# Store waits carried over a stage boundary, and one weight load placed before another, in a fused attention and mixture-of-experts kernel

## What was changed

At the first boundary the waits for the stores of q, k and v leave the end of `conv_inputs`. They stand instead in `conv_attention`: on SyncE as its first instruction, on GpSimd after the first of the three constants (`ones`, which is now filled first), and on VectorE after its wait for the constants. TensorE waits for one constant where it waited for three (the branch of large scores still waits for three). The store semaphores are allocated outside the blocks and are not cleared.

At the second boundary the first expert's w1 is loaded by SyncE in `token_stage`, behind its last other load, into `loads`, a tile that first holds the token stage's attention chunks and later is the experts' staging tile. In `experts` VectorE then splits w1 of expert 0 before the first rows (`split_xt(0)`) and no longer after them.

```diff
@@ conv_inputs, sync
             sp.wait_ge(first_in, (4 + 4 + 1) * 16)
             sp.wait_ge(margins_in, 2 * 16)
-            for s in range(2):
-                sp.wait_ge(stored[s], CHUNKS // 2 * SLOT_STORES)
-                sp.wait_ge(tok_stored[s], CHUNKS // 2 * 16)
@@ conv_attention
+        def wait_stores(engine):
+            for i in range(2):
+                engine.wait_ge(stored[i], B * NC // 2 * 5 * 16)
+                engine.wait_ge(tok_stored[i], B * NC // 2 * 16)
+
         @block.sync
         def _(sp):
+            wait_stores(sp)
             for counter in o_stored:
                 sp.sem_inc(counter, 1)
             sp.sem_inc(kv_in[0], 5 * 16)
...
             pool.sem_inc(scaled, 1)
+            nc.gpsimd.memset(ones[:], 1.0).then_inc(consts_set, 1)
+            wait_stores(pool)
             nc.gpsimd.memset(minus[:], -1.0).then_inc(consts_set, 1)
-            nc.gpsimd.memset(ones[:], 1.0).then_inc(consts_set, 1)
             nc.gpsimd.memset(diag[:], 0.0).then_inc(consts_set, 1)
...
             dve.wait_ge(consts_in, 3 * 16)
             dve.wait_ge(consts_set, 3)
+            wait_stores(dve)
...
-            pe.wait_ge(consts_set, 3)
+            pe.wait_ge(consts_set, 1)
...
             def attend_shifted():
+                pe.wait_ge(consts_set, 3)
@@ token_stage
-        a_in = sb("fa", [P, LOADS, KT, W])
+        a_in = loads[:].rearrange("p (l k n) -> p l k n", l=LOADS, k=KT)
...
             assert fills == FILLS
+            sp.wait_ge(proj_mm, CHUNKS)
+            sp.dma_start(loads[:, 0:KT * w1.shape[2]].rearrange("p (k f) -> p k f", k=KT), w1[0:1].rearrange("a (k p) f -> p (a k) f", p=P)
+                         ).then_inc(w1_first_in, 16)
@@ experts
-        whole = sb("ewhole", [P, KT * F])
+        whole = loads[:, 0:KT * F]
...
             def load_w1(expert, e):
                 one = bass.ds(expert, 1)
-                sp.dma_start(w1_in_sb, w1[one].rearrange("a (k p) f -> p (a k) f", p=P)).then_inc(w1_in, 16)
+                if expert:
+                    sp.dma_start(w1_in_sb, w1[one].rearrange("a (k p) f -> p (a k) f", p=P)).then_inc(w1_in, 16)
...
             def split_w1(expert, e):
-                dve.wait_ge(w1_in, (expert + 1) * 16)
+                dve.wait_ge(w1_first_in, 16)
...
+            split_w1(0, 0)
             split_xt(0)
-            split_w1(0, 0)
             split_w2(0, 0)
             each_pair(dve, two_experts)
```

More of the change, by code:

```diff
@@ L52, in then, with conv_inputs @@
         self.engine.wait_ge(self.sem, self.base + self.n)
-def conv_inputs(nc, x, w_qkv, b_qkv, group_mean, head_sum, eye, qh, ql, kh, kl, v_img, v_tok, small_scores,
+def conv_inputs(nc, x, w_qkv, b_qkv, group_mean, head_sum, eye, qh, ql, kh, kl, v_img, v_tok, small_scores, stored, tok_stored,
                 k_first, v_first, q_first):
@@ L150, in conv_inputs @@
         margins_in = sem("c_margins_in")
-        stored = [sem(f"c_stored{i}") for i in range(2)]
-        tok_stored = [sem(f"c_tok_stored{i}") for i in range(2)]
         block = ctx.enter_context(nc.Block(no_gpsimd_drain=True))
@@ L447, in load_values, with conv_attention @@
                     ).then_inc(loaded, 16)
-def conv_attention(nc, spent, k_first, v_first, q_first, qh, ql, kh, kl, v_img, v_tok, w_pe, b_pe, eye, small_scores, attn):
+def conv_attention(nc, spent, stored, tok_stored, k_first, v_first, q_first, qh, ql, kh, kl, v_img, v_tok, w_pe, b_pe, eye, small_scores, attn):
     with ExitStack() as ctx:
@@ L504, in conv_attention @@
         q_sb = [q_first, sb("aq", [P, HG, QW], F32R)]
+        ones = sb("aones", [P, HD])
         probs = sb("aprobs", [P, RING * HG, QW])
@@ L511, in conv_attention @@
         minus = sb("aminus", [P, P])
-        ones = sb("aones", [P, HD])
         rden = sb("arden", [P, QW])
@@ L923, in token_stage @@
 def token_stage(nc, spent, attn, x, w_proj, bp_cols, eye, w_key, temperature, bias, near_masks, gate_w, gate_b_row, capacity, rank, base,
-                trash_place, prefix, token_ids, near_only, t2, slots, results, to_slot, weight):
+                trash_place, prefix, token_ids, near_only, t2, slots, results, to_slot, weight, loads, w1, w1_first_in):
     with ExitStack() as ctx:
@@ L2243, in _, with experts @@
             pool.wait_ge(scattered, TT * 16)
-def experts(nc, slots, spare_rows, w1, b1_cols, w2, b2, eye, capacity, results, weight, all_finite):
+def experts(nc, loads, w1_first_in, slots, spare_rows, w1, b1_cols, w2, b2, eye, capacity, results, weight, all_finite):
     with ExitStack() as ctx:
@@ L2266, in experts @@
         PARTS = ((HI, HI), (HI, LO), (LO, HI))
-        whole = sb("ewhole", [P, KT * F])
-        w1_in_sb = whole[:].rearrange("p (k f) -> p k f", k=KT)
-        w2_in_sb = whole[:].rearrange("p (f c) -> p f c", f=FT)
+        whole = loads[:, 0:KT * F]
+        w1_in_sb = whole.rearrange("p (k f) -> p k f", k=KT)
+        w2_in_sb = whole.rearrange("p (f c) -> p f c", f=FT)
         w1_sb = sb("ew1", [P, 2, 2, KT, F], F32R)
@@ L2286, in experts @@
         finite = sb("efinite", [R, 1])
-        weight_noughts = sb("eweight_noughts", [P, TT])
+        weight_noughts = loads[:, KT * F:KT * F + TT]
         weight_total = sb("eweight_total", [P, 1])
@@ L2402, in high_w1 @@
                 dve.wait_ge(hid_mm, (expert - 1) * RT * FT)
-                dve.wait_ge(w1_in, (expert + 1) * 16)
+                dve.wait_ge(w1_in, expert * 16)
                 nc.vector.tensor_copy(w1_sb[:, e, HI], w1_in_sb).then_inc(w_high, 1)
@@ L2468, in _ @@
             nc.vector.tensor_scalar(finite[:], total[:], 0.0, None, ALU.is_equal).then_inc(finite_done, 1)
-            st.then(nc.vector.tensor_scalar(weight_noughts[:], weight[:], 0.0, None, ALU.mult))
-            st.then(nc.vector.reduce_sum(weight_total[:], weight_noughts[:], AX.X))
+            st.then(nc.vector.tensor_scalar(weight_noughts, weight[:], 0.0, None, ALU.mult))
+            st.then(nc.vector.reduce_sum(weight_total[:], weight_noughts, AX.X))
             nc.vector.tensor_scalar(weight_finite[:], weight_total[:], 0.0, None, ALU.is_equal).then_inc(finite_done, 1)
@@ L2711 @@
     attn = scratch("attn", (BG, P, N))
+    stored = [nc.alloc_semaphore(f"c_stored{i}") for i in range(2)]
+    tok_stored = [nc.alloc_semaphore(f"c_tok_stored{i}") for i in range(2)]
     with nc.sbuf_tensor("k_first", [P, HG, N], F32R) as k_first, nc.sbuf_tensor("v_first", [P, NT, P], F32) as v_first, \
             nc.sbuf_tensor("q_first", [P, HG, QW], F32R) as q_first:
-        spent = conv_inputs(nc, ap["x"], ap["w_qkv"], ap["b_qkv"], ap["group_mean"], ap["head_sum"], ap["eye"], qh, ql, kh, kl, v_img, v_tok, small_scores,
+        spent = conv_inputs(nc, ap["x"], ap["w_qkv"], ap["b_qkv"], ap["group_mean"], ap["head_sum"], ap["eye"], qh, ql, kh, kl, v_img, v_tok, small_scores, stored, tok_stored,
                     k_first, v_first, q_first)
-        spent = conv_attention(nc, spent, k_first, v_first, q_first, qh, ql, kh, kl, v_img, v_tok, ap["w_pe"], ap["b_pe"], ap["eye"], small_scores, attn)
+        spent = conv_attention(nc, spent, stored, tok_stored, k_first, v_first, q_first, qh, ql, kh, kl, v_img, v_tok, ap["w_pe"], ap["b_pe"], ap["eye"], small_scores, attn)
     out = nc.dram_tensor("out_0", (B, CH, N), F32, kind="ExternalOutput").ap()
@@ L2721 @@
     weight = nc.alloc_sbuf_tensor("weight", [P, TT], F32)
+    loads = nc.alloc_sbuf_tensor("loads", [P, 3 * KT * W], F32)
+    w1_first_in = nc.alloc_semaphore("w1_first_in")
     t2 = nc.alloc_sbuf_tensor("t2", [P, TT, CH], F32)
@@ L2726 @@
                 ap["near_masks"], ap["gate_w"], ap["gate_b"], capacity, ap["rank"], ap["base"], ap["trash_place"], ap["prefix"],
-                ap["token_ids"], near_only, t2, slots, results, to_slot, weight)
+                ap["token_ids"], near_only, t2, slots, results, to_slot, weight, loads, ap["w1"], w1_first_in)
     near = nc.values_load(near_only[0:1, 0:1], min_val=0, max_val=1)
@@ L2736 @@
                 scatter_tokens(nc, xn2, to_slot, slots, near_only)
-    experts(nc, slots, ap["spare_rows"], ap["w1"], ap["b1_cols"], ap["w2"], ap["b2"], ap["eye"], capacity, results, weight, all_finite)
+    experts(nc, loads, w1_first_in, slots, ap["spare_rows"], ap["w1"], ap["b1_cols"], ap["w2"], ap["b2"], ap["eye"], capacity, results, weight, all_finite)
     combine(nc, results, weight, t2, ap["eye"], all_finite, out)
```

## The program it belongs to

```python
# x: (4, 256, 48, 48) float32; 8 heads of 32; 8 experts of 256 -> 1024 -> 256
# layer 0
v = group_norm(x)
qk, v4 = conv1x1(v, w_qk, b_qk), conv1x1(v, w_v, b_v)
attn = softmax(q @ k * SCALE)                  # 2304 tokens per image, all pairs
x = x + conv1x1(attn @ v + dwconv3x3(v4), w_proj, b_proj)
# layer 1, on tokens t = x as (4, 2304, 256)
t = t + windowed_attention(layer_norm(t), K)   # window of 24 tokens
logits = layer_norm(t) @ gate_w + gate_b       # 9216 tokens, each goes to its best expert
buf[expert, place] = token                     # capacity 1440 per expert
hmid = relu(buf @ w1[e] + b1[e])               # 256 -> 1024
ybuf = hmid @ w2[e] + b2[e]                    # 1024 -> 256
t = t + ybuf[expert, place] * gate_probability
```

## Where the time went without the edit

| | before |
|---|---|
| median of 3 runs | 2876.44 us (2869.53 to 2882.14) |
| the profiled execution: its own time, and its span | 2878.45 us, 2876.7 us |
| busy: PE, DVE, ACT, POOL | 2679.3, 2280.2, 1674.0, 524.7 us |
| mean granted TensorE clock | 0.958 |

### One profiled run, no edit

How to read it: one execution, slowest core, us unless ns; L and a number is a source line. 1 busy time by engine, 2 the same in 40 slices (tenths; PEclk the granted TensorE clock), 3 DMA queues, 4 the chain that set the end, 5 groups by cost and what they waited for, 6 DMA issues and landing times. The chain is left out here.

```text
span 2876.7 us, 48238 instructions
## 1 busy us (share of the span) xinstructions
PE 2679.3 (93%) x17373; PEld 1687.1 (59%) x17373; DVE 2280.2 (79%) x3132; ACT 1674.0 (58%) x1883; POOL 524.7 (18%) x342
## 2 busy tenths in 40 slices
PE   6876999999999999999999998799998699999994
PEld 6775444444444444444444444476665599999993
DVE  6653899998999989999999998466766587778864
ACT  4554888887888878888888886344442122222222
POOL 2332011111011111111111111112234122211210
PEclk9998999999999999999999999898997799999995
DMA  6896231431523314224224110754332322322218
GB/s 240 298 294 229 55 89 43 91 75 23 109 57 76 89 44 98 68 51 87 69 55 89 43 43 25 244 182 124 113 110 66 98 77 77 90 79 74 76 39 265
DMA packets 185439, 298.77 MB, mean 104 GB/s; under 512 B 21080, under 2 KB 156448, under 8 KB 181088
## 3 DMA queue, kind: packets, MB, share of 16 engines
q1 hardware_dynamic: 170591, 264.48, 33.9%
q0 software_dynamic: 8064, 21.54, 2.4%
q10 hardware_dynamic: 6528, 9.44, 0.9%
HBM read 166.95 MB, written 119.02 MB: 99 GB/s over the span
## 5 line engine op out<-in xcount | busy, mean ns | idle before, releaser
L751 ACT ACTIVATE aprobs<-ass 128x1440 f32<-128x1440 f32 (+1 forms) x960 | 1217.3, 1322 | 299.4 <-PE ass L811 296.0
L682 DVE TENSOR_TENSOR asums<-asums,aprobs 128x1920 f32<-128x1920 f32 (+1 forms) x400 | 875.9, 2244 | 57.7 <-ACT aprobs L751 57.6
L2387 ACT ACTIVATE erelu<-eph,eb 128x480 f32<-128x480 f32 x192 | 127.0, 661 | 431.9 <-PE eph L2496 425.2
L626 POOL TENSOR_TENSOR ao<-ao,arden 128x480 f32<-128x480 f32 (+1 forms) x40 | 108.0, 2700 | 1303.6 <-DVE arden L688 1303.6
L825 PE MATMUL aso<-aprobs,v_first 128*32 128x480 f32 (+1 forms) x2880 | 329.4, 560 | 0.0
L825 PE MATMUL aso<-aprobs,av 128*32 128x480 f32 (+1 forms) x2880 | 328.0, 558 | 0.0
L2509 PE MATMUL epy<-ew,ehid 128*120 128x256 f32 x2304 | 275.6, 280 | 0.2 <-DVE ehid L2399 0.2
L2509 PEld LDWEIGHTS epy<-ew,ehid 128*120 128x120 f32 x2304 | 271.2, 182 | 0.4 <-DVE ehid L2399 0.4
L2496 PE MATMUL eph<-ext,ew 128*128 128x480 f32 x1152 | 258.1, 383 | 6.8 <-issue 6.2
L2496 PEld LDWEIGHTS eph<-ext,ew 128*128 128x128 f32 x1152 | 216.6, 190 | 41.4 <-issue 6.6
L811 PE MATMUL ass<-q_first,k_first 128*128 128x480 f32 (+1 forms) x864 | 219.9, 386 | 21.3 <-issue 17.6
(11 more groups left out here) (207 smaller groups left out, 3157.9 us busy)
## 6 DMA issues: line engine op xcount, KB each, us to landing
ewhole<-w SPq DMA_DIRECT2D x16, 1024.0 KB, 6.5
slots<-fzeros SPq DMA_DIRECT2D x30, 396.0 KB, 5.2
ex<-slots SPq DMA_DIRECT2D x24, 495.0 KB, 5.0
cx<-x SPq DMA_DIRECT2D x12, 768.0 KB, 7.3
qh<-chi SPq DMA_DIRECT2D x24, 384.0 KB, 3.3
kh<-chi SPq DMA_DIRECT2D x24, 384.0 KB, 4.0
ql<-clo SPq DMA_DIRECT2D x24, 384.0 KB, 4.3
kl<-clo SPq DMA_DIRECT2D x24, 384.0 KB, 4.6
```

What stands on the lines that cost most here:

```text
L626: nc.gpsimd.tensor_tensor(o_sb[:, i, 0:w], o_sb[:, i, 0:w], rden[:, 0:w], ALU.mult).then_inc(scaled, 1)
L682: nc.vector.tensor_tensor(total, first, probs[:, slot:slot + HG, 0:w], ALU.add).then_inc(add_done, 1)
L751: nc.scalar.activation(probs[:, slot:slot + end - t, 0:w], ps_s[:, t % BANKS:t % BANKS + end - t, 0:w], ACT.Exp, scale=SCALE).then_inc(exp ...
L2387: nc.scalar.activation(relu[:, f % 2], ps_h[f % 4][:, 0:RW], ACT.Relu, bias=b1_sb[:, e, f:f + 1]).then_inc(relu_done, 1)
```

## Forecast, written ahead of the run

TensorE was taken to bound the kernel, standing still at two block boundaries and busy almost throughout behind both. Gains of 5 and 3.7 us, together about 9, gave 2867.5 us, range 2859 to 2876.

## On the chip

New time over old: 0.9968, so close to no change.

| | before | after |
|---|---|---|
| median | 2874.2 us (2868.01 to 2886.21, 20 runs) | 2863.15 us (2856.9 to 2873.02, 20 runs) |
| ratio | | 0.9968, 95% interval 0.9959 to 0.9978 |
| the profiled execution: span | 2876.7 us | 2868.8 us |
| busy: PE, DVE, ACT, POOL | 2679.3, 2280.2, 1674.0, 524.7 us | 2685.7, 2280.4, 1673.9, 526.8 us |
| mean granted TensorE clock | 0.958 | 0.958 |

The 20 times of the changed kernel lie in two groups, 11 from 2856.90 to 2863.65 us and 9 from 2868.75 to 2873.02, so its median stands at the edge of the first; the profiled execution, 2870.56 us, is of the second.

A forecast was written before the change was run, and what follows sets the result against it.

The forecast's parts named there:

- first boundary: Start of the attention block: first matmul at about 265.2 instead of 270.3, a gain of 5 us.
- second boundary: Start of the experts' block: early w1 lets matmuls start sooner and w2 land sooner; counted at 3.7 us.
- the flight of the last stores: Start of attention: GpSimd's semaphore clears no longer wait out the stores' 4.2 us or more; worth about 3.3 us.
- two constants that TensorE no longer awaits: Start of attention: TensorE's first matmul no longer waits for the two later constants; worth 1.9 us, less a little.
- SyncE's announcement of the first queries: Start of attention: still comes only once the stores are in, near 264, so TensorE can't start before that.
- The start of the first hidden tile: Experts' block: w1 is split while the rows arrive, so the first matmuls come 3.5 us sooner.
- the sooner w2: Experts' block: w2 lands about 9 us sooner and hidden splits don't wait for it, but not all 9 comes through.
- The ground: Experts' first hidden tile: TensorE's own matmuls, partly at the lower clock, set the pace, limiting the gain from w2.
- The way to no gain: Token stage: the early 1 MB load delays token rows by up to 6.2 us, first boundary gives only 4: 2878.

## Review

### Why the prediction was right

The forecast was 2867.5 us, 9 less than before; measured were 2863.15 against 2874.2 us, 9.2 less by the ratio (0.9968, 0.9959 to 0.9978). The main cause is that TensorE gets going sooner in two places: 5.1 us at the attention's first matmul, and 5.9 us from the experts' first load to their second tile, of which 3.7 are a sooner first matmul. Kernels with one half of the change alone came out 6.0 us (2.6 to 9.8) and 8.0 us (4.3 to 11.5) under the kernel before. Their sum, 14, is more than the whole, and the intervals are too wide to divide the 9.2; the division rests on the stretches of the traces.

The first boundary was put at 5 us: 3.3 for the flight of the last stores, 1.9 less a little for two constants that TensorE no longer awaits. From the last stores' issue to the first matmul the traces give 11.92 us before and 6.81 after, 5.1 less. GpSimd's first constant comes 3.3 us sooner after that issue (5.53 us against 8.86), and TensorE follows it by 1.28 instead of 3.06 us. The claim that SyncE's announcement of the first queries would also keep TensorE from starting before 264 was sound, but by these times it didn't bind: SyncE issued its first load at 263.86, and TensorE started at 264.87, 1.16 us after the end of the one constant that it awaits, as it started 1.16 us after the end of the third one before. The Trainium skill, in "DMA: Bandwidth & Descriptors", section "Rules for kernel authors", advises to issue a transfer early, compute, and wait on its semaphore late; the 3.3 us agree with it.

The second boundary was put at 3.7 us and gave 5.9, the term that was mis-sized. The start of the first hidden tile was counted well: 3.5 us by the prediction, 3.7 by the traces (10.4 us after the block's first load in the mean of three kernels with the change, 14.1 in three without). Behind that start the sooner w2 was given 0.2 us, on the ground that TensorE's own matmuls, partly at the lower clock, would set the pace. It gave 2.2: the stretch from the first hidden matmul to the second tile takes 26.4 us in the mean of the three kernels without it, 24.15 in the three with it.

The ground was half right. With the change TensorE's matmuls do set the pace: it passes the first tile's 48 without a wait, in 12.1 to 12.4 us. But the pace read from the kernel before (36 matmuls in 10.89 us) was no constant. In the first 6 us the granted clock was 0.50 there and 0.70 to 0.74 in the three traces with the change. That sooner rise pays only because a wait behind it is gone too. A hidden tile goes through four PSUM banks, TensorE's output buffers; the 37th matmul needs ScalarE's third activation, that one needs the first hidden split, and on VectorE this split stands behind the split of w2. So the third activation was through 10.8 to 11.4 us after the first hidden matmul without the change, and 6.7 to 7.9 with it. With only the store waits changed the clock was 0.70 as well and the 36 matmuls took 9.73 us, but TensorE then stood still for 1.16 us until that activation was through. With w2 alone held back, at a clock of 0.75, it stood still for 2.61 us, the 12 matmuls behind that took 4.25 us at 0.64 instead of 2.90 at 1.00, and the stretch took 28.4. At the clock of 0.50 the wait that a sooner w2 can take away was 0.55 us in the kernel before, so without the sooner clock the term might have come out nearer to the 0.2 predicted; no run shows it. Nor does any show why the clock rose sooner. In the four traces with w1 split before the rows TensorE stood still for 2.70 us before the first hidden matmul and the clock was 0.70 to 0.75; in the three without it that was 6.21 us, and the clock 0.50, 0.70 and 0.50.

The way to no gain, that the early 1 MB load delays the token rows still being scattered, didn't come. (Its price, 2878, is 6.2 us lost and 4 won; it leaves out the second boundary's 3.7, with which it is about 2875.) The load was issued at 2173.6 us in the changed kernel's first profile, and the token stage took 440.8 to 451.8 us in the five traces with it, 442.5 and 445.8 in the two without it. What differs is TensorE's busy time on the same 1896 matmuls, 387.9 to 401.2 us; the rest of the stage is 50.6 to 52.9 us with the load and 52.1 and 52.6 without. With the load early and the rows still split first, the experts' start was as in the kernels without it (40.7 against 39.7 and 41.1 us), so that load by itself neither costs nor brings anything that shows.

That the forecast of 9 meets the 9.2 so closely is in part luck. The traces give 5.1 and 5.9, together 11.0, as do the medians; the prediction's terms were 5 and 3.7. The median forecast was also counted from 2876.44, the median of three executions, where twenty gave 2874.2. All of these lie in the interval of 6.3 to 11.8, and what moves a single execution by as much is the token stage. The same kernel took 451.8 us for it at a granted clock of 0.86 and 441.2 at 0.89. The Trainium skill, in "TensorE: Matmul & The Clock Gate", section "What's actually happening", says of the start of a kernel that the number of matmuls at the lower clock varies from run to run; the two traces show such a difference in the middle of one. A second measurement of the changed kernel, with six executions that all came out at 2857 to 2860 us, gave 17 us less (13.8 to 20.4), outside the first interval. Whether the change itself makes the higher clock likelier is open; no run settles it.

### What to carry to other kernels

A wait for stores at the end of a stage belongs in front of the first read of what they store, on the queue that reads; everything that needs no stored data then runs under the flight, and what remains is the longest of the other starting chores (here GpSimd's clearing of semaphores and one constant, done 5.65 us after the last stores' issue). Where one staging tile serves two weights in turn, the first one's release is the date of the second one's load: look at the order in which the engine that frees it works, since a load moved early without that order changed brought nothing that shows (40.7 us at the experts' start, against 39.7 and 41.1). A gain at a boundary is best read from the stretch between two events of the trace, when the whole run varies by more than the gain.

### What the runs showed of the hardware

The granted clock of one stage differed between two executions of the same kernel, 0.86 and 0.89: the same 1896 matmuls took 401.2 and 389.0 us, and the stage 451.8 and 441.2. The stretch of the experts behind it, which showed a clock of 1.00, repeated within 0.03 us in seven traces (521.55 to 521.58). A standstill of TensorE of 2.6 us, with a clock of 1.00 before its next matmul, was followed by a stretch at 0.64, in which 12 matmuls took 4.25 us, where 2.90 was the time at 1.00.
